# Other turns of the PSUM places in a two-layer graph network, and ten sums a batch on GpSimd instead of eight

### What does this kernel compute?

```python
# layer 0: graph convolution, residual, layer norm
x1 = layernorm(x + relu(A_norm @ x @ W.T + b))
# layer 1: one message for each ordered pair of nodes (i, j), a small MLP on it
hi = x1 @ W1[:H];  hj = x1 @ W1[H:]
h = relu(hi[:, None, :] + hj[None, :, :] + b1)          # 128 x 128 x 128
y = layernorm(h @ W2 + b2) * gamma + beta               # 128 x 128 x 128
out = layernorm(x1 + einsum('ij,ijh->ih', adj, y))
```

### What was edited?

```diff
-    SUMMED = (8, 9, 11, 13, 14, 15, 2, 3)
-    HERE = 6
-
-    GATE = (5, 6, 9, 11, 13, 14, 0, 1)
-    SUMBUF = 4
+    SUMMED = (8, 9, 10, 11, 13, 14, 15, 2, 3, 5)
+    HERE = 7
+
+    GATE = (5, 6, 7, 9, 11, 13, 14, 0, 1, 2)
+    SUMBUF = 5
     RING = 3
 
-    TURN = [p % RING for p in range(PAIRS - 1)] + [1]
+    TURN = (0, 1, 2, 0, 1, 2, 0, 1, 2, 0, 2, 1, 2, 0, 1, 2)
...
                 add_uv(s, 1, first)
+                add_uv(s, 2, first)
                 if not first:
                     newton(s - 1, 1)
                     weights(s - 1, 1, back)
                     weights_by_node(s - 1, 1)
...
                 if not last:
-                    add_uv(s, 7, first)
+                    add_uv(s, 8, first)
+                    add_uv(s, 9, first)
                 if not first:
                     finish(s - 1, back)
...
-                ac.wait_ge(uplusv_ready, (s - 1) * len(SUMMED) if p == SUMMED[-1] else (s - 1) * len(SUMMED) + (n + 1))
+                ac.wait_ge(uplusv_ready, (s - 2 if n >= HERE and p >= LEAD else s - 1) * len(SUMMED) + (n + 1))
...
-                        if ahead in SUMMED and not (first and ahead == SUMMED[-1]):
+                        if ahead in SUMMED and not (first and SUMMED.index(ahead) >= HERE and not wraps):
                             summed_units(s, ahead)
...
-            pe.wait_ge(a_moved, BATCH * PAIRS - 3)
+            pe.wait_ge(a_moved, BATCH * PAIRS - 2)
...
-            warm(16, TURN[PAIRS - 4])
+            warm(16, TURN[PAIRS - 3])
```

More of the change, by code:

```diff
@@ L399, in iteration @@
                     weights_by_node(s - 1, 1)
-                add_uv(s, 2, first)
+                add_uv(s, 3, first)
                 if not last:
                     layer0_rstd(s + 1)
-                add_uv(s, 3, first)
+                add_uv(s, 4, first)
                 raw_variance(s, 0)
                 variance(s, 0)
-                add_uv(s, 4, first)
+                add_uv(s, 5, first)
                 if not last:
                     keep_x1(s + 1, ahead)
-                add_uv(s, 5, first)
+                add_uv(s, 6, first)
                 newton(s, 0)
@@ L413, in iteration @@
                 if not last:
-                    add_uv(s, 6, first)
+                    add_uv(s, 7, first)
                 if not first:
```

### What does the profiler show before the change?

The page is one execution under the profiler, slowest core; times in us unless marked ns, Lnnn a source line. Parts: engine busy times, 40 slices in busy tenths (PEclk is TensorE's granted clock), DMA queues, the critical chain, the costliest instruction groups (busy, mean ns, idle before and its releaser), DMA issues.

```text
span 2361.4 us, 172356 instructions
## 1 busy us (share of the span) xinstructions
PE 2334.8 (99%) x72758; PEld 2040.3 (86%) x72758; DVE 2312.9 (98%) x8792; ACT 2214.3 (94%) x4743; POOL 1302.7 (55%) x2557
## 2 busy tenths in 40 slices
PE   7999999999999999999999999999999999999998
PEld 6888888888888888888888888888998888888887
DVE  7999999999999999999999999999999999999998
ACT  7999999999999999999999999999999999999996
POOL 3555555555555555555555555555555555555553
PEclk9999999999999999999999999999999999999999
DMA  1000000000000000000000000000000000000000
GB/s 27 9 13 8 13 13 9 13 8 13 13 9 13 12 10 13 8 13 13 8 13 13 9 13 8 13 13 8 13 9 12 13 8 13 13 9 13 11 7 7
DMA packets 39030, 26.86 MB, mean 11 GB/s; under 512 B 4528, under 2 KB 38448, under 8 KB 38448
## 3 DMA queue, kind: packets, MB, share of 16 engines
q1 hardware_dynamic: 37584, 17.06, 2.7%
q10 hardware_dynamic: 864, 0.33, 0.1%
HBM read 13.18 MB, written 4.19 MB: 7 GB/s over the span
## 4 chain that ended last, share of the span: by engine, by line
PE 97%; ACT 2%; issue 0%; DVE 0%; DMA 0%; ACTq 0%; POOL 0%; POOLq 0%; DVEq 0%
PE ring L810 75%; PE contr L827 18%; PE misc L795 3%; ACT a L689 1%; ACT h L680 1%; DMA b1c<-in_b 0%; ACT h L672 0%; PE misc L836 0%; PE ring L801 0%; ACT h L666 0%; ACTq L765 0%; ACT uv L694 0%; DVE acc L496 0%; ACT uv L697 0%; POOLq L54 0%
## 5 line engine op out<-in xcount | busy, mean ns | idle before, releaser
L810 PEld LDWEIGHTS ring<-w2m,h 128*32 128x32 f32 x65536 | 1838.3, 110 | 262.2 <-issue 242.3
L810 PE MATMUL ring<-w2m,h 128*32 128x128 f32 x65536 | 1925.0, 273 | 7.6 <-ACT a L689 2.6
L456 DVE BATCH_NORM_STATS2 st<-a 128x6 f32<-128x256 f32 x4096 | 1444.7, 409 | 21.8 <-ACT a L689 21.3
L689 ACT ACTIVATE a<-ring 128x1024 f32<-128x1024 f32 x1024 | 1202.5, 1174 | 116.7 <-PE ring L810 116.4
L448 DVE TENSOR_SCALAR h<-uv 128x128 f32<-128x128 f32 x3584 | 838.2, 286 | 0.7 <-ACT uv L697 0.7
L353 POOL TENSOR_TENSOR uplusv<-uv 128x512 f32<-128x512 f32 x510 | 531.8, 1043 | 479.9 <-DVE h L448 475.5
L680 ACT ACTIVATE h<-uv 128x128 f32<-128x128 f32 x2056 | 658.4, 411 | 0.1
L827 PE MATMUL contr<-a,z 128*32 128x512 f32 x4096 | 552.3, 592 | 0.0
L672 ACT ACTIVATE h<-uplusv 128x512 f32<-128x512 f32 x510 | 328.4, 644 | 0.0
L666 ACT ACTIVATE h<-uv 128x128 f32<-128x128 f32 x512 | 210.7, 412 | 0.0
L312 POOL TENSOR_TENSOR nw<-y,var 128x64 f32<-128x64 f32 x127 | 42.5, 335 | 216.0 <-ACT y L715 216.0
(11 more groups left out here) (83 smaller groups left out, 1085.4 us busy)
## 6 DMA issues: line engine op xcount, KB each, us to landing
adjn<-in_adj SPq DMA_DIRECT2D x64, 64.0 KB, 1.8
nodes<-in_x SPq DMA_DIRECT2D x64, 64.0 KB, 2.1
adjt<-in_adj_t SPq DMA_DIRECT2D x64, 64.0 KB, 2.7
out<-adjn SPq DMA_DIRECT2D x64, 64.0 KB, 2.2
ident<-in_ident ACTq DMA_DIRECT2D x1, 64.0 KB, 2.2
w0t<-in_w_t ACTq DMA_DIRECT2D x1, 64.0 KB, 2.3
b0r<-in_b ACTq DMA_DIRECT2D x1, 64.0 KB, 3.1
w2raw<-in_w SPq DMA_DIRECT2D x1, 64.0 KB, 3.0
```

The costliest lines, as they stand in the source:

```text
L456: last = ve.bn_stats(st[:, n0:n0 + 2, :].rearrange("p e c -> p (e c)"), a[:, g, 2 * b * HID:2 * (b + 1) * HID])
L689: ac.activation(a[:, 2 * p:2 * p + 2, :].rearrange("p g x -> p (g x)").rearrange("p (c w e) -> p c e w", c=4, e=2), ring[:, r:r + 2, :].re ...
L810: last = pe.matmul(ring[c:c + 32, 2 * TURN[p] + half, HID * e:HID * (e + 1)], h[:, p % HRING, half * UNITS + e, c:c + 32], w2m[:, :], star ...
```

### How long did it take before?

| | |
|---|---|
| median of 3 runs | 2359.37 us (2358.87 to 2360.38) |
| the profiled execution / its span | 2363.35 us / 2361.4 us |
| PE busy | 2334.8 us (99%) |
| VectorE (DVE) busy | 2312.9 us (98%) |
| ScalarE (ACT) busy | 2214.3 us (94%) |
| GpSimd (POOL) busy | 1302.7 us (55%) |
| share of PE in the chain that ended last | 97% |
| VectorE's unit of h, L448 | 3584 instructions, 838.2 us busy |
| ScalarE's single unit of h, L680 | 2056 instructions, 658.4 us busy |
| ScalarE's single unit for VectorE's missing one, L666 | 512 instructions, 210.7 us busy |
| ScalarE's ReLU of four summed units, L672 | 510 instructions, 328.4 us busy |
| GpSimd's sum, L353 | 510 instructions, 1043 ns each |

### Did it help?

Run time went down by 0.98%.

The changed kernel takes 2336.34 us (2335.75 to 2337.68, 4 runs) against 2359.6 us (2358.87 to 2360.38, 4 runs): a ratio of 0.9902, 95% interval 0.9889 to 0.9914.

A forecast was written before the change was run, and what follows sets the result against it. TensorE was taken to bound the kernel; removing its stall of about 0.32 us in each of 63 batch elements saves 20 us, with start and end hardly moving. Likeliest 2340 us, 2335 to 2353 us in 8 of 10 cases.

The forecast's parts named there:

- TensorE bounds the kernel, and the gain is its stall: Whole batch element: TensorE takes 36.28 us, would need 35.96 us without stalls; the change can win only stall.
- Size of the stall: Pair 15 loses 0.25 us, pairs 0 and 1 lose 0.07 us; about 0.32 us a batch element, 20 us over 63.
- The copy of pair 13 comes a hair late, and that is the stall: Ahead of pair 15: the copy ends at 1215.61 us, TensorE finishes pair 14 at 1215.71 us; this costs 0.25 us.
- The new short reuses do not stall: At pair 12, reusing pair 10's place: about 3 us for a copy of 1.14 us, so no stall.
- The second part keeps others from taking its place: VectorE, busy 36.01 of 36.28 us an element: two units fewer keep other waits from replacing the vanished stall.
- sizes of the relief: Two units fewer give back 0.47 us on VectorE and about 0.45 us on ScalarE.
- GpSimd's later chain fits: GpSimd rises from 20.4 to 22.5 us an element; weights and finish come about 1 us later, against over 2 us slack.
- The rival, sums that slow VectorE: Sums slow VectorE; TensorE waits about 0.5 us more an element, time 2371 us; slower by over 0.2% had chance 0.05.

### Why was the prediction right, and where it was not?

**The main cause.** The kernel became 23.3 us faster because TensorE, which is on the critical path throughout, no longer waits for PSUM places at pairs 15 and 1 of each batch element. (A pair is 64 small matmuls, about 1.75 us; it writes one of three places, and a place is free again once ScalarE has copied it out. Before the change pair 15 reused the place of pair 13, and pair 1 that of the pair 15 ahead of it, with one pair between; ScalarE makes four units of h for a later pair before it copies pair 13.) With the new places alone, and the eight sums of before, the kernel took 2336.53 us against 2336.34 us for the full change; with the ten sums alone it took 2360.22 us against 2359.92 us for the kernel before. Per batch element the gain is 0.38 us: 0.27 us at pair 15 and 0.11 us at pair 1. The sums contribute nothing that can be measured.

**TensorE bounds the kernel, and the gain is its stall: right.** From element to element the period fell from 36.33 us to 35.95 us, and 35.96 us was predicted for TensorE without stalls.

**Size of the stall: right for pair 15, too small for pair 1.** The prediction took 0.25 us for pair 15 and 0.07 us for pairs 0 and 1 from one batch element, 0.32 us together and 20 us in all. With the short reuse put back at pair 15 only, the kernel took 2353.43 us: pair 15's share is 0.27 us, and pair 1's 0.11 us. Together that is the 0.38 us an element of the long stretch, and it accounts for the 3 us that the sum fell short. The one element that was read (36.28 us) was cheaper than the mean of all (36.33 us); dividing the long stretch of the kernel before by its 63 elements would have given the mean.

**The copy of pair 13 comes a hair late, and that is the stall: right, but late against what was left open.** Pair 15 lost 0.27 us although the copy ended about 0.1 us before TensorE was through with pair 14. Pair 1 lost time likewise; the copy of pair 15 and pairs 0 and 1 in the kernel before:

```profile
1218.89 1.14 ACT L689 ACTIVATE a<-ring 128x1024 f32<-128x1024 f32 x1
1218.56 3.57 PE ring L810 x128
```

The copy ends at 1220.03 us. Pair 0 is half of an undelayed 3.49 us and so is done at 1220.31 us; the release is 0.28 us early and still costs 0.08 us (3.57 us instead of 3.49 us). Read the same way in over 50 batch elements of the kernel before, the copy of pair 13 ends 0.09 us ahead on average and 0.27 us is lost, the copy of pair 15 ends 0.26 us ahead and 0.10 us is lost. Lead and loss add up to 0.36 us both times. So an estimate from these readings is that TensorE needs a place free about 0.36 us before the matmuls under way end, and loses what is missing. With the short reuse at pair 15 but none at pair 1, the copy of pair 15 ended 0.25 us ahead too, and pairs 0 and 1 lost nothing. With the short reuse kept at pair 15 but ScalarE copying pair 13 before it made four other units, the copy ended 0.55 us ahead and the kernel took 2335.89 us. So it was the lateness of that one copy in ScalarE's order, not the reuse after one pair as such. The Trainium skill, "Perfetto Trace Analysis", section "Optimization Strategy", says of a gap that repeats on the engine that should be saturated that it "can mean there isn't enough SBUF/PSUM for the next tile to be allocated". The traces agree in so far as the gap was a wait for a PSUM place; but it went without any more PSUM, with the same three places in another order, or with another order of ScalarE's work.

**The new short reuses do not stall: right.** With the new places pair 12 reuses the place of pair 10, and pair 10 that of pair 8. The prediction gave the copy of pair 10 about 3 us before pair 12 needs the place. The timeline of ScalarE in the changed kernel has it here:

```profile
1192.60 1.19 ACT L691 ACTIVATE a<-ring 128x1024 f32<-128x1024 f32 x1 [0.70 <-PE ring L812]
```

It ends at 1193.79 us, and TensorE starts pair 12 at 1195.60 us, 1.8 us later; ScalarE had even waited 0.70 us to begin it. The prediction did not look at the other new short reuse, pair 10 after pair 8. It is as harmless:

```profile
1187.17 1.17 ACT L691 ACTIVATE a<-ring 128x1024 f32<-128x1024 f32 x1 [0.63 <-PE ring L812]
```

This copy of pair 8 ends at 1188.34 us, and pair 10 starts at 1190.81 us, 2.5 us later.

**"The second part keeps others from taking its place": wrong.** This was the step that failed. It took the two more sums on GpSimd as needed to keep VectorE from becoming the next limit. The prediction set VectorE's busy time of 36.01 us against 35.96 us that TensorE needs. With the eight sums kept and only the places changed, VectorE did the same instructions in 35.86 us of busy time an element, and TensorE reached its period of 35.96 us without it. Its busy time before, 35.97 us, was not a floor: the page's row of the layer norm statistics went from 1444.7 us to 1440.9 us for the same 4096 instructions, and read 1447.4 us in the full change. That is 0.1 us an element apart, and the step rested on 0.05 us. That h is made three pairs ahead of its use may cover small delays; no run changed this lead. The sizes of the relief were off as well: VectorE's busy time fell by 0.31 us an element (2266.18 to 2246.37 us in the stretch) where 0.47 us was predicted, ScalarE's by 0.61 us (2172.48 to 2134.13 us) where 0.45 us was. The relief was spare, not needed.

**GpSimd's later chain fits: right.** GpSimd's busy time rose to 22.3 us an element (1403.07 / 63), 22.5 us was predicted. Its weights of the second half are finished here, in the timeline of the changed kernel:

```profile
1181.64 0.32 POOL L327 TENSOR_TENSOR z<-nw 128x64 f32<-128x64 f32 x1
```

That is 1181.96 us, and the contraction that reads them comes after pair 7, which ends at 1184.43 us: 2.5 us of slack. In the kernel before it was 2.6 us, so the delay was 0.2 us and not the 1 us that was predicted. The extra sum fell into time in which GpSimd had waited for ScalarE's inverse root (that wait sank from 216.0 us to 78.6 us in all, and to 103.7 us with the sums alone). The rival, sums that slow VectorE, did not come: its unit took 287 ns with ten sums and 286 ns with eight.

### What carries over to other kernels?

Where a few buffers go round and their number doesn't divide the work, choose where the short reuse falls: put it where other work of the writer (here 0.44 us and 0.86 us besides a pair, ahead of pair 12) stands between, and where the engine that empties the buffer is waiting for the writer, not where it has other work queued ahead of the copy. Then judge a release by how long before the need it comes: 0.1 us early still cost 0.27 us here, 0.26 us early cost 0.10 us, and 0.52 us or 0.55 us early cost nothing. Read such small losses as a mean over many rounds and not from one. And before paying for relief of an engine that is 98% busy, run the other half of the change alone: here it ran at full gain without the relief.

### What was not expected of the hardware?

A wait that is met 0.1 us before TensorE runs out of work isn't free. With the short reuse put back at pair 15 only, the weight loads of pair 14 ended 0.27 us before its matmuls and 0.18 us before the copy did. The loads began again 0.12 us after the copy's end, having stopped for 0.29 us, and the pair took 0.27 us longer, though its h had been ready for 4 us (the last instruction for it, ScalarE's, ended at 1205.99 us, and its matmuls began at 1210.19 us). So the release came in time for the matmuls and too late for the weight loads, which run ahead of them. The profile books this as "issue" and as a longer piece of matmuls; in the 63 elements of the kernel before it names ScalarE's copy once, with 0.3 us, and only the repeating seam of 5.24, 0.05 and 1.95 us shows it. The Trainium skill, "TensorE: Matmul & The Clock Gate", section "Step-by-step: what each phase is for", says that weight loads are pulled ahead of matmuls under way. By that rule, a wait that holds the loads back takes this overlap away for a moment. The gap in the loads agrees; that this overlap is the whole of the 0.27 us was not measured by itself.
